# The third pair's y product ahead of the first convolution, and the mixing weights in three float32r passes

**Profiler page.** How to read it: one execution, slowest core, us unless ns; L and a number is a source line. 1 busy time by engine, 2 the same in 40 slices (tenths; PEclk the granted TensorE clock), 3 DMA queues, 4 the chain that set the end, 5 groups by cost and what they waited for, 6 DMA issues and landing times.

```text
span 353.9 us, 8069 instructions
## 1 busy us (share of the span) xinstructions
PE 345.1 (98%) x2811; PEld 320.4 (91%) x2811; DVE 229.7 (65%) x634; ACT 85.1 (24%) x171; POOL 113.0 (32%) x85
## 2 busy tenths in 40 slices
PE   7979999999999999999999999999999999999996
PEld 6769889999899999989899998989999898999885
DVE  5877897856566584756658475665847565674542
ACT  5325270302213040221304022130402213030110
POOL 4335406133242403324240332424132242411100
PEclk9999999999999999999999999999999999999999
DMA  6956654425152432515252251424224142503202
GB/s 228 366 151 199 146 186 103 95 72 110 59 102 72 111 86 80 117 37 102 69 116 81 81 115 52 88 72 113 82 87 107 65 81 85 95 1 86 35 30 91
DMA packets 41343, 35.87 MB, mean 101 GB/s; under 512 B 16424, under 2 KB 33392, under 8 KB 41328
## 3 DMA queue, kind: packets, MB, share of 16 engines
q1 hardware_dynamic: 38524, 30.40, 33.6%
q10 hardware_dynamic: 2804, 5.28, 4.5%
HBM read 17.68 MB, written 9.46 MB: 77 GB/s over the span
## 4 chain that ended last, share of the span: by engine, by line
PE 93%; DVE 4%; DMA 1%; issue 1%; ACT 1%; POOL 0%; ACTq 0%; DVEq 0%; POOLq 0%
PE ps_c L1240 16%; PE ps_y L1177 8%; PE ps_z L1304 8%; PE ps_z L1305 8%; PE ps_z L1313 7%; PE ps_z L1360 7%; PE ps_z L1359 7%; PE ps_z L1364 7%; PE ps_y L1223 6%; PE ps_s L1199 4%; PE ps_z L1266 2%; PE ps_s L1210 2%; PE ps_t L1321 2%; DMA xg<-x_sb 1%; PE ps_t L1256 1%
## 5 line engine op out<-in xcount | busy, mean ns | idle before, releaser
L534 POOL TENSOR_TENSOR c_lo<-c_sb,c_hi 128x1024 fp32r<-128x1024 f32 x15 | 36.0, 2401 | 130.3 <-ACT c_hi L705 120.6
L1240 PE MATMUL ps_c<-toep_sb,xg 128*128 128x128 f32 x512 | 63.9, 278 | 0.3 <-DMA xg<-x_sb 0.3
L1240 PEld LDWEIGHTS ps_c<-toep_sb,xg 128*128 128x128 f32 x512 | 59.7, 191 | 1.4 <-DMA xg<-x_sb 0.4
L1304 PE MATMUL ps_z<-a_hi,c_hi 128*128 128x264 f32 x224 | 60.0, 300 | 0.0
L503 POOL TENSOR_TENSOR kT<-yT,qk 128x512 f32<-128x512 f32 (+1 forms) x32 | 31.8, 1015 | 84.0 <-DVE yT L854 84.0
L1305 PE MATMUL ps_z<-a_lo,c_hi 128*128 128x264 f32 x224 | 56.6, 283 | 0.0
L1033 DVE TENSOR_TENSOR o_sb<-ps_z,x_sb 128x512 f32<-128x512 f32 x31 | 21.4, 692 | 51.1 <-PE ps_z L1364 48.7
L1359 PE MATMUL ps_z<-b_hi,zt_hi 128*128 128x512 f32 x112 | 43.7, 390 | 0.0
L1360 PE MATMUL ps_z<-b_lo,zt_hi 128*128 128x512 f32 x112 | 43.7, 390 | 0.0
L1305 PEld LDWEIGHTS ps_z<-a_lo,c_hi 128*128 128x128 f32 x224 | 42.3, 189 | 0.0
L1304 PEld LDWEIGHTS ps_z<-a_hi,c_hi 128*128 128x128 f32 x224 | 42.2, 188 | 0.0
(11 more groups left out here) (186 smaller groups left out, 565.7 us busy)
## 6 DMA issues: line engine op xcount, KB each, us to landing
x_sb<-in_x SPq DMA_DIRECT2D x16, 512.0 KB, 3.5
xg<-x_sb SPq DMA_DIRECT2D x124, 64.5 KB, 2.5
out<-o_sb SPq DMA_DIRECT2D x31, 256.0 KB, 2.0
a_raw<-in_a_t ACTq DMA_DIRECT2D x4, 528.0 KB, 5.8
b_raw<-in_b_t ACTq DMA_DIRECT2D x4, 512.0 KB, 6.5
bias_bc<-bias_d SPq DMA_DIRECT2D x28, 64.0 KB, 3.2
wk<-in_pair_w SPq DMA_DIRECT2D x2, 256.0 KB, 4.2
toep_sb<-in_toep ACTq DMA_DIRECT2D x1, 512.0 KB, 4.1
```

The costliest lines, as they stand in the source:

```text
L534: nc.gpsimd.tensor_tensor(c_lo[:], c_sb[:], c_hi[:].bitcast(F32), ALU.subtract).then_inc(clo_rdy, 1)
L1240: last = nc.tensor.matmul(ps_c[j][:, g * P:(g + 1) * P], xg[:, j, g, k:k + M], toep_sb[:, g, k, :], start=(k == 0), stop=(k == 1))
L1304: nc.tensor.matmul(bank, c_hi[:, q, :], a_hi[:, q, cols], start=(q == 0), stop=False)
```

**Starting point.**

| What | Value |
|---|---|
| Time, median of 3 runs | 357.08 us (357.05 to 357.4) |
| Profiled execution | 355.63 us |
| Span of its profile | 353.9 us |
| TensorE matmul (PE) busy | 345.1 us, 98% |
| VectorE (DVE) busy | 229.7 us, 65% |
| GpSimd (POOL) busy | 113.0 us, 32% |
| ScalarE (ACT) busy | 85.1 us, 24% |
| PE's share of the chain that ended last | 93% |
| Granted TensorE clock | 1.00 of full speed |

**Task.**

```python
def reference(...):                      # x is 32 x 64 x 1024, float32
    x = x + attn(cond(x, cond_128, ...), ...)
    x = x + ffn(cond2(x, cond_128, ...), ...)
    return x
# cond:  att = softmax(mlp(cond_128))                 # 8 experts
#        agg_w = einsum('bk,koi->boi', att, weight)   # a 64 x 64 mixing matrix for each batch
#        out = agg_w @ x + bias                       # y in the kernel
# attn:  4 heads of 256; q, k, v are x times a vector each; causal sigmoid(scores), no softmax
# cond2: convolution of width 9 over 1024 columns, 4 groups, and a bias from cond_128
# ffn:   router (top 16 of 64), z = x @ A.T (64 experts of rank 8), times gate, out = z @ B.T * 2
```

**Change tried.** The y product of the third pair, (1, 0), moves from the third step to the end of the first, behind that of the second pair. For it the third pair's x is loaded early into the buffer that held `wk0`, its weights are taken from on-chip memory, its addition of the bias (`y_out`) and its kT are moved ahead as well, and bias rows are loaded by SyncE. VectorE takes one piece of `a_lo` from GpSimd. The router's two small products of the first pair move into the z product. `agg` makes its eight products as three float32r passes each: GpSimd splits the kernels, ScalarE rounds the attention weights, VectorE makes their rest. At the end the last pair's transposes move into the output product ahead of them, and its first output product goes to another PSUM bank.

```diff
                    r_sb[:].rearrange("p h d -> p (h d)")[:, 0:S * NK].rearrange("p (s k) -> p s k", k=NK)]
+        x_third = wk0[:].rearrange("p f s k -> p (f s k)").rearrange("p (h d) -> p h d", h=H)
+        att_hi, att_lo = (b_hi[:, i, 0:CS * CH * B].rearrange("p (k b) -> p k b", b=B) for i in range(2))
+        pm_hi, pm_lo = (b_hi[:, i, 0:2 * SW] for i in (2, 3))
         agg_sb = [c_sb[:].rearrange("p q m -> p (q m)"), o_sb[:].rearrange("p j c -> p (j c)")]
...
+        def is_third(pair):
+            return pair is not None and isinstance(pair[0], int) and number(pair) == 2
+
+        def x_of(pair):
+            return x_third if is_third(pair) else x_sb[pair[1]]
...
+            def bias_first(n, k):
+
+                sp.dma_start(bias_bc[n % 2][:, :, k, :],
+                             bias_d[2 * n:2 * n + 2, k * S:(k + 1) * S].rearrange("(a b) s -> a b s", a=1)
+                             .to_broadcast([P, 2, S])).then_inc((bias_in, cbias_in)[k][n % 2], 16)
+
...
                 for j in range(1 if is_first(pair) else 2):
-                    for g in range(G):
+                    for g in range(1 if is_second(pair) and j else G):
                         lo = j * S + g * GC
                         sp.dma_start(xg[:, j, g, 0:M + 1],
...
+            sp.wait_ge(bias_sb_rdy, 1)
+            sp.dma_start(bias_d, bias_sb[:].rearrange("b k s -> b (k s)")).then_inc(bias_out, 16)
+            sp.wait_ge(bias_out, 16)
+            bias_first(1, 0)
+            bias_first(0, 1)
+            sp.wait_ge(bm_rdy, 2)
+            bias_first(2, 0)
             sp.wait_ge(zeros, 1)
             sp.wait_ge(agg_rdy[0], 2)
             agg_pair(0, wt_sb, wt_in)
-            agg_store(0, agg_t)
+            for j in range(2):
+                sp.dma_start(wt_sb[0][j * S:(j + 1) * S, j * S:(j + 1) * S],
+                             agg_sb[0][4 + j:P:B, :]).then_inc(wt_in[0], 16)
+            agg_store(0, agg_t, range(2))
...
                     nxt = None
                 if is_first(c):
                     regroup(c)
+                    agg_store(0, agg_t, range(2, CH))
                     sp.wait_ge(agg_rdy[1], 2)
                     agg_pair(1, wn_sb, wn_in)
-                    sp.wait_ge(scratch_out[0], CH * 16)
-                    load_weights(nxt, 0)
-                    load_pair(nxt)
-                    load_bias(nxt, 0)
-                    agg_store(1, agg_n)
+                    bias_first(1, 1)
+                    agg_store(1, agg_n, range(CH))
                 elif nxt is not None:
                     load_bias(nxt, 0)
+                if is_second(c):
+                    sp.wait_ge(scratch_out[0], CH * 16)
                 if c is not None and not is_first(c):
                     regroup(c)
                 if is_second(c):
...
             x_round(0)
+            kernels = pm[:, cm["wk_t"].start:cm["wk_n"].stop]
+            pool.wait_ge(pm_in, 16)
+            nc.gpsimd.tensor_copy(pm_hi, kernels).then_inc(pm_hi_rdy, 1)
+            pool.wait_ge(pm_hi_rdy, 1)
+            nc.gpsimd.tensor_tensor(pm_lo, kernels, pm_hi.bitcast(F32), ALU.subtract).then_inc(pm_lo_rdy, 1)
...
             def step(a, c, f):
-                if a is not None:
+                if a is not None and not is_third(a):
                     bind_k(a)
                 if is_first(a):
                     x_round(1)
                 if is_second(a):
                     pool.wait_ge(c_step, 3)
                     a_low(0)
-                    a_low(1)
+                    bind_k((1, 0))
                 if is_first(f):
-                    pool.wait_ge(gate_rdy, 1)
+                    pool.wait_ge(c_step, 5)
                 if a is not None and not is_first(a) and not is_second(a):
                     x_low(a)
...
                                  ACT.Copy).then_inc(bias0_rdy, 1)
+            act.wait_ge(cond_dve, 5)
+            nc.scalar.activation(att_hi, att16[:], ACT.Copy).then_inc(att_hi_rdy, 1)
             act.dma_start(toep_sb[:], toep).then_inc(toep_in, 16)
...
                                      ACT.Copy).then_inc(bias_sb_rdy, 1)
-                act.wait_ge(bias_sb_rdy, 1)
-                act.dma_start(bias_d, bias_sb[:].rearrange("b k s -> b (k s)")).then_inc(bias_out, 16)
-
-            def bias_load(b, k):
-
-                act.dma_start(bias_bc[b][:, :, k, :],
-                              bias_d[2 * b:2 * b + 2, k * S:(k + 1) * S].rearrange("(a b) s -> a b s", a=1)
-                              .to_broadcast([P, 2, S])).then_inc((bias_in, cbias_in)[k][b], 16)
+
+            def x_third_load():
+
+                act.wait_ge(wk_step, 2)
+                act.wait_ge(x_in[0], 16)
+                act.dma_start(x_third.rearrange("p h d -> p (h d)"), x[2 * P:3 * P, :]).then_inc(x_in[0], 16)
+
+            def regroup_rest(pair):
+
+                act.wait_ge(x1_rdy, 4)
+                act.wait_ge(c_mm, 2)
+                for g in range(1, G):
+                    lo = S + g * GC
+                    act.dma_start(xg[:, 1, g, 0:M + 1],
...
                 if is_first(a):
-                    bind_k_last_head(a)
+                    bind_k_last_head()
                     bias_rows()
                 if is_first(c):
                     regroup_second(c)
-                    bind_k_last_head(a)
                 if f is not None:
                     query_out(f)
+                if is_first(f):
+                    regroup_rest(c)
+                if f is not None:
                     router_exp(f)
                 if is_first(f):
                     x_high(a)
                 if a is not None:
                     scores_tanh(a)
                 if is_first(a):
+                    x_third_load()
                     agg_out(0, 0)
                 if is_first(c):
                     a_high(0)
                     act.wait_ge(zeros, 1)
                     act.wait_ge(agg_rdy[0], 2)
                     act.dma_start(wt_sb[1][0:S, 0:S], agg_sb[0][2:P:B, :]).then_inc(wt_in[1], 16)
-                    act.wait_ge(bias_out, 16)
-                    bias_load(1, 0)
-                    bias_load(0, 1)
-                    bias_load(1, 1)
                     agg_out(1, 0)
                     agg_out(1, 1)
...
             nc.vector.tensor_tensor(x_lo[0][:], x_sb[0][:], x_hi[0][:].bitcast(F32),
                                     ALU.subtract).then_inc(xlo_rdy, 1)
+            dve.wait_ge(att_hi_rdy, 1)
+            nc.vector.tensor_tensor(att_lo, att16[:], att_hi.bitcast(F32), ALU.subtract).then_inc(att_lo_rdy, 1)
...
                 wait(dve, o_out[j], n * 16)
                 if is_first(pair):
                     dve.wait_ge(wn_in[1], 32)
                     dve.wait_ge(scratch_out[1], CH * 16)
                 nc.vector.tensor_tensor(o_sb[:, j, :].rearrange("p (q m) -> p q m", q=4),
-                                        ps_z[j][:].rearrange("p (q m) -> p q m", q=4),
+                                        bank[:].rearrange("p (q m) -> p q m", q=4),
                                         x1_sb[par][:, 4 * j:4 * j + 4, j:j + M], ALU.add).then_inc(o_rdy, 1)
 
...
                 if c is not None:
                     residual(c)
                 if is_first(f):
-                    a_low(2)
-                    a_low(3)
+                    for i in range(1, PIECES):
+                        a_low(i)
                 if a is not None and not is_first(a) and not is_second(a):
                     bias_mask(a, 0)
                     bias_mask(a, 1)
-                if a is not None:
+                if a is not None and not is_third(a):
                     y_out(a)
                 if is_second(a):
                     bias_mask(a, 0)
                     final((f[0], 0), 1)
                 if a is not None:
                     masked(a)
+                if is_second(a):
+                    y_out((1, 0))
                 if c is not None:
                     conv_out(c, 0)
...
+                pe.wait_ge(att_hi_rdy, 1)
+                pe.wait_ge(att_lo_rdy, 1)
                 pe.wait_ge(bias0_rdy, 1)
                 if form == 1:
                     pe.wait_ge(wn0_rdy, 2)
                 for s in range(2):
-                    last = nc.tensor.matmul(bank[:, s * SW:(s + 1) * SW],
-                                            att16[:, (2 * j + s) * CH:(2 * j + s + 1) * CH, :]
-                                            .rearrange("r c b -> r (c b)"),
-                                            pm[:, cm[("wk_t", "wk_n")[form]]], start=True, stop=True)
+                    rows = slice((2 * j + s) * CH, (2 * j + s + 1) * CH)
+                    cols = slice(form * SW, (form + 1) * SW)
+                    for i, (w, k) in enumerate(((att_hi, pm_hi), (att_hi, pm_lo), (att_lo, pm_hi))):
+                        last = nc.tensor.matmul(bank[:, s * SW:(s + 1) * SW],
+                                                w[:, rows, :].rearrange("r c b -> r (c b)"), k[:, cols],
```

(83 more changed lines are left out.)

**After the run.** Run time went up by 0.86%.

The changed kernel takes 360.09 us (median of 6 runs, 356.16 to 360.91). The ratio is 1.0086, with a 95% interval from 1.0059 to 1.0114: slower by 0.9%. It is estimated from all the runs and is not the quotient of the two medians, which is 1.0102. The profiled execution took 360.36 us, with a span of 358.8 us against 353.9 us.

What follows compares the result with a forecast made beforehand. The prediction took TensorE, busy 98% of the span, to bound the kernel. Its sum was 357.08 - 1.3 (moved y product) - 0.4 (end) = 355.4 us, with a range from 354.5 to 356.6 us.

Steps and rivals of the forecast that it cites:

- forecast gain of 1.7 us: Whole kernel: 1.3 us from the moved y product and 0.4 us at the end, taken from 357.08 us.
- fills that gap: Start: the third pair's y product, about 2.0 us, fills TensorE's 1.94 us wait for kT before the second pair's scores.
- is untouched: First convolution: it waited for regrouped rows by DMA at 26.59 us; that chain stays, so it does not start sooner.
- The term for the moved y product: From the starting gap to the attention product: of about 2.0 us, about 1.3 us gained, as that product awaits GpSimd's subtraction.
- The term for the mixing passes: Mixing weights' last four products: 1.89 us before, perhaps 0.5 us less, paying almost nothing since the first convolution starts no sooner.
- strongest way to a slower time: At 8.5 to 10 us GpSimd's new operations hold up VectorE's weight copy; kernel about 358 us; chance of slower 0.06.
- The term for the end: Last pair: moved transposes and another bank remove the 0.35 us VectorE wait and a little of ScalarE's: 0.4 us gained.

**Why the prediction was wrong.**

**The main cause.** The forecast was 355.4 us; the kernel took 360.09 us, 0.9% more than before. It is the order of SyncE's queue. The change gave SyncE the store and the loads of the bias rows and put them ahead of its half of the second pair's weights. The queue stood until the store had landed at 20.25 us, issued three loads, and issued the weights at 23.06 us instead of 18.56 us. TensorE waited 4.18 us for them. With the bias rows back on ScalarE's queue the ratio to the kernel before fell from 1.0086 to 1.0001 (0.9988 to 1.0014), about 3 us. That took away the loss, and of the forecast gain of 1.7 us nothing showed yet. The same transfers moved alone in the kernel before raised its ratio to 1.0064 (1.0039 to 1.009).

**The step that failed.** The prediction said that the third pair's y product "fills that gap" ahead of the second pair's scores, and that the chain that regroups rows for the first convolution "is untouched". Both take the second pair's y product and SyncE's transfers to start when they did. It had no term for the bias rows that the change put into SyncE's queue, ahead of that pair's weights. In their place the y product of the second pair came 4.44 us late (25.65 instead of 21.21 us), and the regrouping was issued at 26.20 us instead of 22.33 us. The sum also began at 357.08 us, where all six runs of the kernel before give 356.44 us; that 0.64 us is not an effect of the change.

The wait for the store's landing lasted 4.8 us, but the weights were ready only at about 18.8 us. From there, 1.43 us went to the landing and 2.81 us to the three loads' issues. With the same transfers moved alone it was about 2.3 and 1.5 us. No run moved the loads without the store, so this split is read from the traces only. The Trainium skill, DMA: Bandwidth & Descriptors, section "Issuing engines are not separate DMA queues", says that issuing on several engines saves only the sequencer's time to issue, as all transfers run on the same 16 DMA engines. The traces agree that the transfer itself is alike: the store landed 4.2 to 5.4 us after its issue from ScalarE in five kernels, and 5.1 to 6.0 us from SyncE in three. What differed is what stood ahead of the weights in the issuing list.

**The granted clock.** Behind the wait TensorE ran at half its clock until about 30 us, and the y product's sixteen instructions took 3.75 us instead of 1.95 us. With 18 unused products in the wait the clock stayed at 1.00 and the same instructions took 2.02 us; in the profiles the clock was worth about 1.8 us. The prediction had no such term. The timed ratio of that kernel was 1.0083 (1.0053 to 1.0112), hardly below the changed kernel's, so how much of the measured time is the clock stays open; in the profiles the late weights alone cost more than half. Open too is why one of the six runs of the changed kernel, at a clock of 1.00, took only 356.16 us, less than every run with the wait filled (357.31 us and more); it has no trace. The Trainium skill, TensorE: Matmul & The Clock Gate, section "What's actually happening", gives 1.2 and 2.4 GHz as the two states, set by how busy TensorE has been lately. The trace agrees: the granted clock was 1.00 before the wait and 0.50 from 24 to 30 us.

**The term for the moved y product (1.3 us gained).** The direction was right, and the size too small, because its limit was not the real one. From the start of the first z product to that of the second pair's z product it took 24.04 us before, 22.28 us in the changed kernel, and 22.27 us with the bias rows on ScalarE, float32 mixing products and the second pair's other weights issued first: 1.76 us less. As forecast, the masked product no longer took 1.43 us beside GpSimd's subtraction, but 0.41 us. The prediction then let the attention product wait for that subtraction, which was to hold back part of the gain. The subtraction took next to nothing: the attention product came right behind the convolution ahead of it, as before. Rows of the changed kernel's timeline:

```profile
48.62 0.41 DVE L974 SCALAR_TENSOR_TENSOR attnT<-th,mask_st 128x256 f32<-128x256 f32 x1
...
49.45 2.38 POOL L562 TENSOR_TENSOR x_lo<-wk,x_hi 128x1024 fp32r<-128x1024 f32 x1 [10.65 <-DVE cprod L981]
...
50.12 1.95 PE L1288 MATMUL ps_c<-toep_sb,xg 128*128 128x128 f32 x16
...
51.88 0.38 PE L1271 MATMUL ps_y<-x_hi,m_hi 128*128 128x256 f32 x1
```

The subtraction ended at 51.83 us, and the attention product began at 51.88 us, with no wait shown: 1.76 us behind the start of the convolution, against 1.70 us in the kernel before. So the subtraction cost at most 0.06 us. What set the pace was VectorE: the chain that ended last runs there through its three pieces of `a_lo` (3.59 us), the router and the masked product, for which the mixing of the scores waited 0.22 us at 49.18 us. From the first z product to the attention product the changed kernel needs 13.60 us, against 15.17 us before, so 1.57 us were won by then instead of 1.3.

With the late weights undone the gain still did not show, because of a second effect of the same queue: a load of the third pair's bias rows and two stores of mixing weights stood ahead of the second pair's other weights (`wn_sb`). With float32 mixing products and the bias rows on ScalarE, these weights were issued at 27.18 us and TensorE waited 0.97 us for them. With them issued first, at 25.40 us, the wait went, and the span fell from 353.4 to 352.1 us. By medians of the timed runs, on two chips, it was 355.05 and 354.46 us; the ratios to the kernel before, 0.9979 (0.9965 to 0.9994) and 0.9944 (0.9924 to 0.9964), lie further apart because the kernel before ran more often at a lower clock on the second chip.

**The term for the mixing passes (nearly nothing).** It was right that quicker passes pay nothing. The last four products took 1.59 us instead of 1.89 us, 0.3 us less and not the 0.5 us thought possible. The danger that the prediction gave as its strongest way to a slower time is real: VectorE's copy of the first pair's weights took 1.02 us instead of 0.19 us beside GpSimd's 1.26 us subtraction and ended with it, and the first y product began at 10.25 us instead of 9.67 us. It was named there and left out of the sum. With the bias rows on ScalarE the copy took 0.62 us, and with float32 products besides 0.19 us; the kernel then took 355.05 us instead of 355.63 us. So the splitting of the mixing weights was worth at most about 0.6 us, and the intervals overlap; it was not the cause of the slower time. The Trainium skill, SBUF — State Buffer, section "SBUF: two separate sides", describes the port pair that VectorE and GpSimd share as an exclusive lock, which the one that started first holds for its whole instruction; the trace agrees, since the subtraction started first, at 8.79 us, the copy ended at 10.10 us and the subtraction at 10.05 us.

**The term for the end (0.4 us gained).** It was wrong in sign. ScalarE's rounding writes the tile that the output product reads, so it cannot start before that product ends, wherever the transposes stand. Moving them into the product only made it end later: from the last product of the last pair's rest (`c_lo`) to the last pair's output product it took 4.85 us with them moved, and 4.66 us with the old order put back and in the kernel before. The freed wait of 0.35 us for VectorE was replaced by one of 0.53 us for ScalarE. The prediction looked at who released the old wait, not at what else the next step needed.

**What to carry to other kernels.**

When a change moves a transfer to another engine's queue, read that queue as an ordered list: a wait for a landing and the issue of every transfer hold back what stands behind them, and a weight load of 16 KB that comes late can cost more than the change gains. Put what TensorE needs next first, and everything that must wait for a store on the queue that has nothing urgent. Before an operation is moved up, check both what it waits for and which readers of its output tile must be done.

**What the runs showed of the hardware.**

- A wait of 3.3 to 4.2 us on TensorE was followed by half the granted clock for several us in the two profiles that show one. Not every run shows a lower clock: the six runs of the changed kernel took 356.16 us at a mean clock of 1.00, 359.59 and 359.82 us at 0.995, and 360.36 to 360.91 us at 0.989 to 0.99.
- Even the kernel before, with its 1.94 us wait, had 5 of 24 runs at 0.994 or 0.995 (356.8 to 357.16 us) beside 19 at 0.998 to 1.00 (355.11 to 356.32 us) on one chip, and 8 of 15 on another. None of these slower runs was traced, so what lowered their clock is open. With the waits of 4.18 and 1.94 us both gone, the clock was 0.999 or 1.00 in all 34 runs of three kernels.
- A store of 16 KB took 4.2 to 6.0 us to land, issued at 14.7 to 15.1 us. In the changed kernel, where it took 5.1 us, the DMA engines carried 277 to 416 GB/s from 14 to 20 us.
- Beside a subtraction of GpSimd, VectorE's copy of 64x64 float32 took 1.02 us in one kernel and 0.62 us in another instead of 0.19 us, and ended within 0.05 us of the subtraction both times.
